# A deformable-convolution stage with two interpolated taps: expansions of 64 rows side by side, and the work order around them

## The edit

Three things change in layer 1, with the same arithmetic. The row-hat partitions are laid out so that each half of the image has both taps in 64 partitions of its own, and the two matmuls of an expansion read 64 rows each (0 to 63 and 64 to 127) in place of 128 with zeros. The 12 table products of the next batch move from one block ahead of the expansions to pairs: one pair between the first two expansions and one after each of the first five share products. The spreads and hats of batch b+1 are made at the end of batch b, and the pads of batch b+2 in batch b; `spread_columns` swaps its two areas, and the places of the next batch are computed ahead of tile 2 in place of tile 3.

```diff
--- before.py
+++ after.py
@@ -321,7 +321,6 @@
     CELLS = WP * WP
     JS, CHUNKS, ZS, COPIES = 4, 3, 2, 12
     XY, BLOCKS, GS = 2 * FETCHED, 8, 2
-    ROWS = slice(0, 2 * DENSE * LANE)
     SPREADS, TAKES, HATS, PRODUCTS = 1 + DENSE, 2 + DENSE, 1 + DENSE, BLOCKS * DENSE
     WIDE = TAPS * 2 * C // CHUNKS
     PIECES = RH * 3
@@ -358,7 +357,7 @@
         frac = sb("frac", [P, NT, XY]); rest = sb("rest", [P, NT, XY])
         gate = sb("gate", [P, NT, FETCHED]); rowg = sb("rowg", [P, 2, NT, FETCHED]); flat = sb("flat", [P, NT, FETCHED])
         idx = [sb(f"idx{u}", [P, NT, FETCHED], I32) for u in range(2)]
-        minus_place = sb("minus_place", [P, 1]); row_of = sb("row_of", [P, 2 * DENSE, BLOCKS, P])
+        minus_place = sb("minus_place", [P, 1]); row_of = sb("row_of", [P, DENSE, BLOCKS, P])
         rowhat = sb("rowhat", [P, HALF]); opening = sb("opening", [P, HALF]); gated_rows = sb("gated_rows", [P, HALF])
         colhat = [sb(f"colhat{a}", [P, 2, HALF]) for a in range(DENSE)]
         share = [sb(f"share{n}", [P, 2, HALF]) for n in range(GS)]
@@ -366,7 +365,7 @@
         p_wide = pb("p_wide", [P, 2, HALF])
         p_z = [pb(f"p_z{n}", [P, WIDE]) for n in range(ZS)]
         p_y = pb("p_y", [P, HALF])
-        area = [p_wide, p_conv]
+        area, column_area = [p_wide, p_conv], [p_conv, p_wide]
         p_wts = p_stat[:, 2 * B:2 * B + NT * 4 * FETCHED].rearrange("p (t m) -> p t m", t=NT)
 
         consts_in = sem("consts_in"); own_dve = sem("own_dve"); norm_done = sem("norm_done")
@@ -466,7 +465,7 @@
             act.wait_ge(pad_clear, 3)
 
             def pads(b, u):
-                if not known(b):
+                if not (known(b) and b < 2):
                     act.wait_ge(z_done, b * (JS * CHUNKS) - JS * CHUNKS)
                 for h in range(2):
                     half = slice(h * C, (h + 1) * C)
@@ -513,31 +512,33 @@
                 act.wait_ge(spread_out, b * SPREADS + 1)
                 if not (known(b) and b == 0):
                     act.wait_ge(rows_gated, b)
-                nc.scalar.activation(rowhat[ROWS], p_wide[ROWS, 0], ACT.Abs, bias=minus_place[ROWS]).then_inc(spread_taken, 1)
-                nc.scalar.activation(opening[ROWS], p_wide[ROWS, 1], ACT.Sigmoid).then_inc(spread_taken, 1)
+                nc.scalar.activation(rowhat[:], p_wide[:, 0], ACT.Abs, bias=minus_place[:]).then_inc(spread_taken, 1)
+                nc.scalar.activation(opening[:], p_wide[:, 1], ACT.Sigmoid).then_inc(spread_taken, 1)
                 act.wait_ge(spread_taken, b * TAKES + 1)
-                nc.scalar.activation(rowhat[ROWS], rowhat[ROWS], ACT.Relu, bias=1.0, scale=-1.0).then_inc(hat_ready, 1)
+                nc.scalar.activation(rowhat[:], rowhat[:], ACT.Relu, bias=1.0, scale=-1.0).then_inc(hat_ready, 1)
 
             def column_hats(b, a):
                 act.wait_ge(spread_out, b * SPREADS + (a + 2))
                 if not (known(b) and b == 0):
                     act.wait_ge(share_ready, b * PRODUCTS + (BLOCKS * (a + 1) - PRODUCTS))
-                nc.scalar.activation(colhat[a][:], area[a % 2][:], ACT.Abs, bias=minus_place[:]).then_inc(spread_taken, 1)
+                nc.scalar.activation(colhat[a][:], column_area[a][:], ACT.Abs, bias=minus_place[:]).then_inc(spread_taken, 1)
                 act.wait_ge(spread_taken, b * TAKES + (a + 3))
                 nc.scalar.activation(colhat[a][:], colhat[a][:], ACT.Relu, bias=1.0, scale=-1.0).then_inc(hat_ready, 1)
 
+            def hats(b):
+                row_hats(b)
+                for a in range(DENSE):
+                    column_hats(b, a)
+
             def main(b, u, left):
-                row_hats(b)
-                if left:
-                    pads(b + 1, 1 - u)
+                if left:
                     take_conv(b + 1)
-                column_hats(b, 0)
-                if left:
                     take_z(b + 1, 1 - u)
-                for a in range(1, DENSE):
-                    column_hats(b, a)
-                if left:
                     open_gates(b + 1)
+                if left == 2:
+                    pads(b + 2, u)
+                if left:
+                    hats(b + 1)
 
             pads(0, 0)
             for b in range(FIRST, B):
@@ -546,8 +547,16 @@
             take_z(0, 0)
             join_groups_scalar(nc, act, B - FIRST, gn_rest, gs, 4)
             open_gates(0)
+            pads(1, 1)
+            hats(0)
             act.wait_ge(norm_done, 2)
-            over_batches(act, main)
+            main(0, 0, 2)
+            with act.Fori(1, B // 2 - 1) as rr:
+                main(rr * 2 - 1, 1, 2)
+                main(rr * 2, 0, 2)
+            main(B - 3, 1, 2)
+            main(B - 2, 0, 1)
+            main(B - 1, 1, 0)
 
         @block.vector
         def _(dve):
@@ -637,7 +646,7 @@
                 dve.wait_ge(hat_ready, b * HATS + 1)
                 if not (known(b) and b == 0):
                     dve.wait_ge(rows_spread, b * PRODUCTS)
-                nc.vector.scalar_tensor_tensor(out=gated_rows[ROWS], in0=opening[ROWS], scalar=2.0, in1=rowhat[ROWS],
+                nc.vector.scalar_tensor_tensor(out=gated_rows[:], in0=opening[:], scalar=2.0, in1=rowhat[:],
                                                op0=ALU.mult, op1=ALU.mult).then_inc(rows_gated, 1)
 
             def shares(b, some):
@@ -657,7 +666,7 @@
                 for t in range(NT):
                     if t == 1 and not (known(b) and b == 0):
                         close(b - 1)
-                    if t == 3 and left:
+                    if t == 2 and left:
                         place(b + 1, 1 - u)
                     upto = PRODUCTS * t // (NT - 1)
                     half = (done + upto) // 2
@@ -693,8 +702,7 @@
                 pe.wait_ge(pad_ready, b * 8 + 8)
                 if not (known(b) and b == 0):
                     pe.wait_ge(conv_taken, b * COPIES)
-                    if not (known(b) and b == 1):
-                        pe.wait_ge(share_ready, b * PRODUCTS - PRODUCTS)
+                    pe.wait_ge(spread_taken, b * TAKES - 1)
                 for q in range(2):
                     nc.tensor.matmul(p_conv[:, q], wconv[:, 0], sides[u][:, q].rearrange("p j w -> p (j w)"), start=True, stop=False)
                     part = slice(q * C, (q + 1) * C)
@@ -719,43 +727,47 @@
             def spread_rows(b, u):
                 pe.wait_ge(place_known, b + 1)
                 if not (known(b) and b == 0):
-                    pe.wait_ge(share_ready, b * PRODUCTS)
+                    pe.wait_ge(share_ready, b * PRODUCTS - 1)
                 for n in range(2):
                     for r in range(4):
                         for a in range(DENSE):
                             for h in range(2):
                                 k = FETCHED + a
                                 channel = r * LANE + (18 + k if n else 2 * k)
-                                lane = slice((2 * a + h) * LANE, (2 * a + h + 1) * LANE)
+                                lane = slice((2 * h + a) * LANE, (2 * h + a + 1) * LANE)
                                 pixels = p_wide[lane, n].rearrange("p (t r w) -> p t r w", t=4, r=4)[:, :, r]
                                 last = nc.tensor.matmul(pixels, ident[:, channel:channel + 1].to_broadcast([P, LANE]),
                                                         fold[u][:, 4 * h:4 * h + 4], start=True, stop=True)
                 last.then_inc(spread_out, 1)
 
             def spread_columns(b, u, a):
-                if a % 2 == 0:
-                    pe.wait_ge(spread_taken, b * TAKES + (2 if a == 0 else a + 1))
-                elif not known(b) or b < B - 1:
-                    pe.wait_ge(conv_taken, b * COPIES + 2 * COPIES)
+                if a:
+                    pe.wait_ge(spread_taken, b * TAKES + 2)
+                elif known(b) and b == 0:
+                    pe.wait_ge(conv_taken, COPIES)
+                else:
+                    pe.wait_ge(share_ready, b * PRODUCTS)
                 k = FETCHED + a
                 for h in range(2):
                     for r in range(4):
                         channel = r * LANE + 2 * k + 1
-                        pixels = area[a % 2][:, h].rearrange("p (t r w) -> p t r w", t=4, r=4)[:, :, r]
+                        pixels = column_area[a][:, h].rearrange("p (t r w) -> p t r w", t=4, r=4)[:, :, r]
                         last = nc.tensor.matmul(pixels, ident[:, channel:channel + 1].to_broadcast([P, P]),
                                                 fold[u][:, 4 * h:4 * h + 4], start=True, stop=True)
                 last.then_inc(spread_out, 1)
 
-            def expand(b, n):
+            def expand(b, n, left):
                 a, j = n // BLOCKS, n % BLOCKS
                 if n == 0:
                     pe.wait_ge(rows_gated, b + 1)
-                if n < 2:
                     pe.wait_ge(spread_taken, b * TAKES + TAKES)
-                else:
+                elif n >= 2:
```

(52 more changed lines are left out.)

## What the kernel has to compute

```python
x = x + _L0_conv_ref(_gn(x), ...)          # convolution with weights of its own at each pixel
offset = conv2d(x, offset_w, offset_b)      # layer 1, with _gn(x) as its x
mask = 2.0 * jax.nn.sigmoid(conv2d(x, mod_w, mod_b))
py = off[:, :, 0] + (ky.reshape(K, 1, 1) + jnp.arange(Ho).reshape(1, Ho, 1) - PAD)
px = off[:, :, 1] + (kx.reshape(K, 1, 1) + jnp.arange(Wo).reshape(1, 1, Wo) - PAD)
y0 = jnp.floor(py); x0 = jnp.floor(px); wy = py - y0; wx = px - x0
...
for yy, xx, wt in corners:                  # four corners
    valid = (yy >= 0) & (yy < H) & (xx >= 0) & (xx < W)
    flat = jnp.clip(yy, 0, H - 1) * W + jnp.clip(xx, 0, W - 1)
    val = val + gather(xf, flat) * (wt * valid)[:, None]
val = val * mask[:, None]
y = jnp.einsum('bckhw,ock->bohw', val, w.reshape(Co, -1, K))
x = x + y
x = x + _L2_conv_ref(_gn(x), ...)
x = x + _L3_conv_ref(_gn(x), ...)
```

## The kernel as it stood

| | before |
|---|---|
| median of 3 runs | 2977.09 us (2974.71 to 2980.1) |
| profiled execution: time, span | 2976.34 us, 2974.5 us |
| granted TensorE clock, mean share of full speed | 0.898 |
| busy over the span | PE 2315.1 us (78%), DVE 2066.0 (69%), ACT 956.6 (32%), POOL 1396.6 (47%) |
| window 1090 to 1180 us, inside layer 1 | PE 72.03 us busy, DVE 59.12, ACT 22.20, POOL 55.10, clock 0.89, DMA share 0.43 |

### One profiled run, no edit

How to read it: one execution, slowest core, us unless ns; L and a number is a source line. 1 busy time by engine, 2 the same in 40 slices (tenths; PEclk the granted TensorE clock), 3 DMA queues, 4 the chain that set the end, 5 groups by cost and what they waited for, 6 DMA issues and landing times. The chain is left out here.

```text
span 2974.5 us, 39789 instructions
## 1 busy us (share of the span) xinstructions
PE 2315.1 (78%) x15188; PEld 1173.6 (39%) x15188; DVE 2066.0 (69%) x2023; ACT 956.6 (32%) x1238; POOL 1396.6 (47%) x1094
## 2 busy tenths in 40 slices
PE   3666648788877878878778788754889988998998
PEld 3545523232232322333223333441555555555555
DVE  4222246558766577665786659878899999999995
ACT  2111142221122211222212220354554554554551
POOL 2000006776555765556655567052445545544542
PEclk9787868888988989889898899796999999999999
DMA  9999945544444434444344443313222222222211
GB/s 363 417 429 430 429 173 153 152 119 115 124 124 125 125 97 125 125 124 128 98 121 126 125 129 93 134 45 84 60 58 85 67 60 85 67 56 84 72 54 57
DMA packets 273068, 419.09 MB, mean 141 GB/s; under 512 B 148292, under 2 KB 223044, under 8 KB 256880
## 3 DMA queue, kind: packets, MB, share of 16 engines
q1 hardware_dynamic: 225072, 282.70, 27.5%
q0 software_dynamic: 47936, 135.56, 16.3%
HBM read 349.75 MB, written 68.33 MB: 141 GB/s over the span
## 5 line engine op out<-in xcount | busy, mean ns | idle before, releaser
L448 POOL DMA_INDIRECT gath<-table,idx x896 | 894.6, 998 | 578.4 <-issue 270.3
L651 DVE TENSOR_TENSOR share<-p_wide,colhat 128x1024 f32<-128x1024 f32 x128 | 156.0, 1219 | 407.4 <-PE p_wide L758 407.1
L767 PE MATMUL p_y<-share,zt 128*64 128x512 f32 x1024 | 291.3, 649 | 111.8 <-DVE share L651 108.5
L758 PE MATMUL p_wide<-gated_rows,row_of 128*128 128x512 f32 x512 | 272.9, 658 | 19.8 <-ACT colhat L525 19.8
L668 DVE TENSOR_TENSOR gath<-gath,p_stat 128x1792 f32<-128x1792 f32 x128 | 257.3, 2010 | 29.0 <-DMA gath<-table,idx 29.0
L1399 PE MATMUL p_state<-xt,tri_early 128*128 128x512 f32 x512 | 235.3, 602 | 28.7 <-DVE prod L1282 28.7
L758 PE MATMUL p_conv<-gated_rows,row_of 128*128 128x512 f32 x512 | 252.3, 615 | 0.0
L291 PE MATMUL acc<-ring,win_a 128*32 128x128 f32 x3072 | 136.0, 344 | 139.6 <-DMA ring<-in_w 110.9
L1165 POOL TENSOR_TENSOR gated<-gated,outw_early 128x512 f32<-128x512 f32 x64 | 136.9, 2139 | 209.5 <-ACT gated L1227 209.5
L1282 DVE TENSOR_TENSOR prod<-p_state,query 128x2048 f32<-128x2048 f32 x80 | 182.0, 2275 | 59.6 <-PE p_state L1409 59.6
L516 ACT ACTIVATE rowhat<-p_wide,minus_place 128x512 f32<-128x512 f32 x16 | 11.0, 687 | 611.5 <-PE p_wide L731 611.5
(11 more groups left out here) (264 smaller groups left out, 4039.6 us busy)
## 6 DMA issues: line engine op xcount, KB each, us to landing
ring<-in_w SPq DMA_DIRECT2D x64, 2304.0 KB, 19.3
hidw<-in_hidw SPq DMA_DIRECT2D x34, 1024.0 KB, 4.9
table<-zt SPq DMA_DIRECT2D x256, 112.0 KB
table<-zt SPq DMA_DIRECT2D x512, 56.0 KB
value<-in_inb_value POOLq DMA_DIRECT2D x16, 1024.0 KB, 7.8
gath<-table,idx POOLq DMA_INDIRECT x896, 2.7
xt<-in_x SPq DMA_DIRECT2D x4, 1024.0 KB, 7.9
resid<-xt SPq DMA_DIRECT2D x32, 128.0 KB, 2.3
```

What stands on the lines that cost most here:

```text
L448: nc.gpsimd.indirect_dma_start(out=gath[:, t % SLOTS, k].rearrange("p n c -> p (n c)"), out_offset=None, in_=tables[u], in_offset=bass.Ind ...
L651: tt(share[n % GS][:], area[n % 2][:], colhat[a][:], ALU.mult).then_inc(share_ready, 1)
L758: last = nc.tensor.matmul(area[n % 2][:, h], row_of[:, 2 * a + h, j], gated_rows[:], start=True, stop=True)
L767: last = nc.tensor.matmul(p_y[h * C:(h + 1) * C], zt[u][:, j // 2, FETCHED + a, j % 2], share[n % GS][:, h], start=(n == 0), stop=False)
```

## Forecast, written ahead of the run

GpSimd's transfers were to bound layer 1 at 72.8 us a batch, 75 us with frictions: 17 us less in 15 steps, about 255 us. Forecast 2724 us, between 2690 and 2790, faster with 0.95.

## Timing with the edit

Change in run time: -8.8%.

The changed kernel takes 2717.77 us, median of 4 runs (2714.65 to 2719.71), against 2978.6 us before (2974.71 to 2986.62) in the same comparison: a ratio of 0.912, 95% interval 0.9099 to 0.9142. The profiled execution took 2719.71 us with a span of 2717.9 us, 256.6 us less than the span before. One execution further down, one of four of the kernel with late pads, took 2952.74 us at a granted clock of 0.707, where the other three had 0.90; it stays out of that kernel's ratio.

A forecast was written before the change was run, and what follows sets the result against it.

The forecast's parts named there:

- The wait at the start of a batch would go, with 3 to 8 us left: Layer 1, batch start: VectorE's 27.42 us wait for the first expansion shrinks to 3 to 8 us.
- Halves of an expansion run side by side in about 1.0 us: TensorE, layer 1: an expansion's two halves, 1.98 us before, overlap as layer 3's 32-row matmuls do.
- let this make room for the table products: TensorE, layer 1: table products move between share products, where TensorE has room, with expansions shortened to about 1.0 us.
- VectorE alone would allow 68 to 72 us a batch: Layer 1: the pace of a batch if only VectorE limited it, about 68 to 72 us.
- GpSimd would be the limit at 72.8 us: Layer 1: GpSimd's transfers, 894.6 us and 270.3 us between them, make 72.8 us a batch and become the limit.
- frictions would make it 75 us: Layer 1: frictions between the engines bring a batch to 75 us.
- The 64.7 us that the prediction took as VectorE's work: Layer 1: a batch of 92.15 us less VectorE's idle 27.42 us, taken as about 64.7 us of work.
- 17 us less in 15 steps, 255 us in all: Layer 1: each of 15 steps from batch to batch gets 17 us shorter, about 255 us together.
- with first fetch and last tail as they were: The first fetch and the last tile's tail stay as before the change.
- The rival: TensorE at the lower clock all along: Short pauses keep TensorE at the lower clock: about 100 us a batch, kernel 3100 us; no separate chance given.

## Review

### Why the prediction was right

**The main cause.** At the start of 14 of the 16 batches VectorE waited 27.4 us for the first expansion, because TensorE first waited for the next batch's pads, convolved it and made its 12 table products. With the pads made a batch ahead and the table products put between the share products, the pause is 0.53 us, and a batch behind the first takes 72.87 us in place of 92.13 us. Putting both back, with everything else of the change kept, brought the pause back to 28.64 us and the time to 2963.3 us, so that the other parts by themselves carry at most 12 us (2975.64 us before); whether the gain needs them was not tried. Putting back the block of table products alone cost 72.6 us (2790.33 us), the late pads alone 67.1 us (2784.91 us). Apart they cost less than together (72.6 + 67.1 = 139.7 us against 245.5 us), because either delay first uses up VectorE's wait for fetches: 115.0 us in the changed kernel, it was 31.4 us with the block, 42.9 us with the late pads and 32.0 us with both. VectorE's waits for expansions nearly add up, with 178.6 and 169.6 us more against 356.8 us more with both.

**The wait at the start of a batch would go, with 3 to 8 us left.** The wait went, but the size lay under the range: VectorE waits 7.3 + 31.9 = 39.2 us for expansions in the whole layer, 2.45 us in each of 16 batches.

**Halves of an expansion run side by side in about 1.0 us.** They took 1.13 us in place of 1.98 us. The Trainium skill's page "TensorEngine Tiling (Array Packing)", section "Key Properties", says that tiles work independently, so that different ones can load weights and multiply in parallel; the trace agrees, with 1.13 us for two tiles of 64 rows. But the prediction let this make room for the table products, and the gain did not need it: with expansions of 128 rows put back alone the kernel took 2719.69 us, as the longer expansions fell into VectorE's wait for fetches (80.6 us in place of 115.0 us). Put alone into the old order, the short expansions saved 23.5 us.

**VectorE alone would allow 68 to 72 us a batch, GpSimd would be the limit at 72.8 us, and frictions would make it 75 us.** The limit is right, and the terms around it were about 2 us too long. GpSimd's transfers and the gaps between them are (894.6 + 271.5) / 16 = 72.88 us a batch, and behind the first batch a step, from one batch's gating of rows to the next, took 72.87 us: the queue ran all but without a stop, the 245.7 us that it had waited for indices before were gone, and frictions added nothing. With one of seven taps left out of the fetches, and VectorE still weighting seven, the step fell to 66.49 us and the time to 2611.62 us; VectorE then waited for no fetch behind the first batch, so this is the pace of VectorE and TensorE, 1.5 us under the range. The 64.7 us that the prediction took as VectorE's work hold short gaps and waits too: it was busy 59.12 of 90 us, about 60.5 us a batch. The kernel before took 2974.55 us with the same tap left out, 2978.4 us with all seven. On why fetches occupy GpSimd at all, the Trainium skill's page "DMA: Bandwidth & Descriptors", section "SWDGE vs HWDGE vs iDMA", says that for transfers issued from GpSimd one of its cores computes the descriptors in software; the trace shows the occupied time, 998 ns a transfer.

**17 us less in 15 steps, 255 us in all, with first fetch and last tail as they were.** That the total is so near is luck: misses of size cancel. (The sum itself gives 2977.09 - 255 = 2722 us, and the forecast says 2724.) The pause of 27.42 us stood in 14 batches and not in 15: in the first batch VectorE waits for the first fetches before and after, so the first step went only from 99.98 to 95.16 us. The other 14 steps lost 19.26 us each, not 17. All 15 together lost 274.4 us. Against that the first gating came 4.3 us later (445.9 against 441.6 us), and the last batch took 12.7 us more from its gating to its last weighted tile (1561.3 to 1624.1 us against 1831.4 to 1881.5 us), since it now ends behind GpSimd's last fetch, issued at 1621.3 us. 274.4 - 4.3 - 12.7 = 257.4 us, and the span fell by 256.6 us. So two steps of the prediction failed: that all 15 steps would gain alike, and that the last tile's tail would stay. When the pace passes to GpSimd, so does the end. With one tap fewer fetched the last batch took 49.7 us in place of 62.8 us, as it did before the change (50.1 us).

The same sum from VectorE's side: it waited 407.4 + 0.5 us for expansions, 29.0 for fetches and 17.0 for row hats before, 453.9 us; and 39.2, 115.0 and 37.5 us after, 191.7 us. That is 262.2 us less, with 7.0 us more busy time on its page.

**The rival: TensorE at the lower clock all along, about 100 us a batch.** It did not come about. The granted clock was 0.93 in a window of 75 us inside the layer (0.89 before). Single passages at the lower level did appear behind a pause: after 3.05 us of idle time a share product took 1.98 us in place of 1.08 us, at a granted clock of 0.50. They cost little: in the 5.60 us of that passage VectorE was busy for 4.93 us and waited 0.35 us for an expansion.

### What to carry to other kernels

Look in the trace for the one instance that carries a group's idle time: here 14 pauses of 27.4 us, always at the same product, pointed at the order of work in one queue, not at the speed of the products. Count in how many batches it stands, and leave the first batch out of a mean that is to show the pace. Before sizing the gain of a shorter wait, take from the rows the queue that will set the pace next (busy time and gaps between its instructions), use that as the floor, and expect the end of the stage to move to that queue's last instruction. Whether an engine is the limit is told by taking some of its work away on both sides of the change: the same saving was worth 106 us after and about 4 us before.

### What the runs showed of the hardware

Longer expansions cost nothing that can be told and kept TensorE's clock up. With expansions of 128 rows put back alone (2719.69 us) the engine was busy 69.84 us of a 75 us window at a granted clock of 1.00, with 64 rows (2717.77 us) 59.73 us at 0.93. So part of the time that short matmuls save is paid back at the lower level behind longer pauses: a share product's record took 703 ns on average with 64 rows and 654 ns with 128. What points to VectorE's waits for fetches as the source of these pauses, and not to short matmuls alone, is that with 64 rows and one tap fewer fetched the granted clock over the 14 steps was 0.98, as with 128 rows and all taps (0.98), against 0.93 in the changed kernel.

The convolution showed the same in the other direction. With the pads made late its records took 1140 ns behind a wait for them, in the changed kernel 619 ns without one, so a wait of about 8 us on TensorE also made the work behind it longer.
